# Macaron layer on 8 cores: a reordered mask, opening of the mixer and last score group, the first FFN's last tile in four parts, V in two halves

### Which function is being tuned?

```python
def _sparsify_2to4(h):                       # of every 4 neighbours keep the 2 of largest magnitude
    a = jnp.abs(h.reshape(B, S, I // 4, 4))
    _, idx = jax.lax.top_k(a, 2)
    ...
def _L0_ffn_ref(x, w_gate, w_up, w_down):
    h = silu(x @ w_gate) * (x @ w_up)            # 512 x 2048 per core
    return _sparsify_2to4(h) @ w_down
def _L0_attn_ref(x, W_q, W_k, W_v, W_o):         # 16 query heads, 4 key/value heads of 32, rotary
    ...
    scores = jnp.einsum('bhqd,bhkd->bhqk', Qr, Kr) / HEAD_DIM ** 0.5
    weights = jax.nn.softmax(scores, axis=-1)
    out = jnp.einsum('bhqk,bhkd->bhqd', weights, V_rep)
    return out.transpose(0, 2, 1, 3).reshape(b, s, d) @ W_o
x = x + 0.5 * _L0_ffn_ref(_layernorm(x), ...)
x = x + _L0_attn_ref(_layernorm(x), ...)
x = x + 0.5 * _L0_ffn_ref(_layernorm(x), ...)   # the same FFN weights as in the first line
```

### What does the change do?

In both FFNs, the first multiplication of block 1 is issued ahead of the last operation of block 0's mask instead of behind it, and in the last block the magnitudes of rows 0 and 1 are compared (both parts at once) before the fourth row has been multiplied; only rows 2 and 3 are compared behind it. In the attention part's opening, the down product of the first FFN's last tile is divided into its four rows, which stand between the turns of tiles 0 and 1; the residual addition of that tile and the clearing come later in the list; V is projected in two halves of 256 tokens, the first one ahead of the third projection. Projections 0 to 2 wait for the residual additions one by one instead of for all four. Maxima 5 and 6 come ahead of the first scores. An interleaved maximum's first pass is issued before the wait for the row maxima. In the last group of heads one scores step comes one place earlier, and the split of the previous group's outputs one unit later. The diff, without a semaphore's declaration and GpSimd's wait for both halves of V:

```diff
@@ -394,15 +395,16 @@
             wait(eng, split_by_pool, p + 1 - by_dve)
 
         FIRST_STEPS = (("down", 0), ("add", 0), ("down", 1), ("add", 1), ("norm", 0), ("down", 2), ("add", 2),
-                       ("norm", 1), ("down", 3), ("add", 3), ("clear", 0), ("turn", 0), ("norm", 2), ("turn", 1),
-                       ("turn", 2), ("norm", 3), ("project", 0), ("rotate", 0), ("turn", 3), ("load_exp", 0),
-                       ("project", 1), ("split", 0), ("rotate", 1), ("project", 2), ("split", 1), ("rotate", 2),
+                       ("norm", 1), ("last_down", 0), ("turn", 0), ("last_down", 1), ("last_down", 2), ("turn", 1),
+                       ("last_down", 3), ("norm", 2), ("add", 3), ("clear", 0), ("project", 0), ("turn", 2),
+                       ("rotate", 0), ("norm", 3), ("project", 1), ("turn", 3), ("split", 0), ("rotate", 1),
+                       ("load_exp", 0), ("v", 0), ("project", 2), ("split", 1), ("rotate", 2),
                        ("project", 3), ("split", 2), ("rotate", 3), ("project", 4), ("split", 3),
-                       ("max", 0), ("rotate", 4), ("max", 1), ("v", 0), ("max", 2), ("max", 3), ("v_turn", 0),
-                       ("max_split", 0), ("max", 4), ("max_turn", 0),
-                       ("max", 5), ("scores", 0), ("subtract", 0), ("split", 4), ("max", 6),
-                       ("scores", 1), ("subtract", 1), ("max", 7), ("scores", 2), ("subtract", 2), ("max_split", 1),
-                       ("max", 8), ("scores", 3), ("subtract", 3), ("max_turn", 1), ("project", 5), ("max", 9),
+                       ("max", 0), ("rotate", 4), ("max", 1), ("v", 1), ("max", 2), ("max", 3), ("v_turn", 0),
+                       ("split", 4), ("max_split", 0), ("max", 4), ("max_turn", 0),
+                       ("max", 5), ("max", 6), ("scores", 0), ("subtract", 0), ("max", 7),
+                       ("scores", 1), ("subtract", 1), ("max_split", 1), ("max", 8), ("scores", 2), ("subtract", 2),
+                       ("max_turn", 1), ("max", 9), ("scores", 3), ("subtract", 3), ("project", 5),
                        ("scores", 4), ("rotate", 5), ("subtract", 4))
 
         LAST_STEPS = (("out", 0), ("add_out", 0), ("out", 1), ("add_out", 1), ("out_early", 2), ("out", 2),
@@ -456,12 +458,14 @@
                     add_scores()
                     if splits:
                         found.append(("max_turn", g + 2))
+                    if j == ADDED_FROM:
+                        add_scores()
                     found.append(("value", j))
                     add_scores()
                     found.append(("sum", j))
                     if kt == TILES - 1 and g < CHUNKS - 1:
                         found.append(("normalise", g))
-                if kt == 0 and g > 0:
+                if kt == (1 if g == CHUNKS - 1 else 0) and g > 0:
                     found.append(("o_split", g - 1))
                 if j == 0:
                     found.append(("split", 5))
@@ -542,7 +546,7 @@
                 load_piece(n)
             for step, index in MIXER:
                 if step == "v_turn":
-                    sync.wait_ge(projected_v, 1)
+                    sync.wait_ge(projected_v, 2)
                     wait_split(sync, EARLY - 1)
                     for to, source in stack_copies(k_parts, k_stack, (0, 1, 0)):
                         sync.dma_start(to, source).then_inc(k_stacked, 16)
@@ -713,8 +717,8 @@
                     turned_high(1, index)
                 if step == "turn_out":
                     turned_high(2, index)
-                if step == "v":
-                    act.wait_ge(projected_v, 1)
+                if step == "v" and index == 1:
+                    act.wait_ge(projected_v, 2)
                     act.activation(o, banks[:, V_BANK, :], ACT.Copy).then_inc(v_copied, 1)
                 if step == "v_turn":
                     act.wait_ge(v_turned, 1)
@@ -787,17 +791,28 @@
                 for at in stored_parts(t) if f == 1 else (slice(0, H),):
                     dve.scalar_tensor_tensor(x[:, t, at], y[:, t, at], 0.5, x[:, t, at], ALU.mult, ALU.add).then_inc(x_added, 1)
 
+            def compare_first_pair(f):
+
+                dve.wait_ge(mag_done, 2 * (f * (BLOCKS + 1) + LAST) + parts(LAST))
+                dve.tensor_tensor(first[:, 0, :], mag[:, 0, :], mag[:, 1, :], ALU.is_ge).then_inc(first_pair_step, 1)
+                dve.tensor_tensor(top[:, 0, :], mag[:, 0, :], mag[:, 1, :], ALU.max).then_inc(first_pair_step, 1)
+                dve.wait_ge(first_pair_step, 3 * f + 2)
+                dve.tensor_tensor(mag[:, 0, :], mag[:, 0, :], mag[:, 1, :], ALU.min).then_inc(first_pair_step, 1)
+
             def compare(f, u, part):
 
 
                 at = part_columns(u, part)
-                even, odd = mag[:, 0:R:2, at], mag[:, 1:R:2, at]
+                pairs = slice(1, 2) if u == LAST else slice(0, 2)
+                even, odd = mag[:, 2 * pairs.start:R:2, at], mag[:, 2 * pairs.start + 1:R:2, at]
                 before = MASK_STEPS * part_index(f, u, part)
                 dve.wait_ge(mag_done, 2 * (f * (BLOCKS + 1) + u) + (3 + part if parts(u) == 2 else 2))
-                dve.tensor_tensor(first[:, :, at], even, odd, ALU.is_ge).then_inc(mask_step, 1)
-                dve.tensor_tensor(top[:, :, at], even, odd, ALU.max).then_inc(mask_step, 1)
+                dve.tensor_tensor(first[:, pairs, at], even, odd, ALU.is_ge).then_inc(mask_step, 1)
+                dve.tensor_tensor(top[:, pairs, at], even, odd, ALU.max).then_inc(mask_step, 1)
                 dve.wait_ge(mask_step, before + 2)
                 dve.tensor_tensor(even, even, odd, ALU.min).then_inc(mask_step, 1)
+                if u == LAST:
+                    dve.wait_ge(first_pair_step, 3 * f + 3)
                 dve.wait_ge(mask_step, before + 3)
                 dve.tensor_tensor(both[:, 0, at], mag[:, 0, at], top[:, 1, at], ALU.is_ge).then_inc(mask_step, 1)
                 dve.tensor_tensor(both[:, 1, at], mag[:, 2, at], top[:, 0, at], ALU.is_gt).then_inc(mask_step, 1)
@@ -814,6 +829,9 @@
                 dve.tensor_tensor(keep[:, 0:R:2, at], first[:, :, at], split[:, :, at], ALU.mult).then_inc(mask_step, 1)
                 dve.wait_ge(mask_step, before + 8)
                 dve.tensor_tensor(keep[:, 1:R:2, at], split[:, :, at], keep[:, 0:R:2, at], ALU.subtract).then_inc(mask_step, 1)
+                if (u, part) == (0, 0):
+
+                    gated(f, 1, 0)
                 dve.wait_ge(mask_step, before + 9)
                 pairs = keep[:, :, at].rearrange("p (a e) n -> p a e n", e=2)
                 dve.tensor_tensor(pairs, pairs, both[:, :, at].unsqueeze(2).broadcast_to((P, 2, 2, width)),
@@ -845,11 +863,10 @@
                             gated(f, u, r)
                         if r == 1 and u > 0:
                             masked_low(f, u - 1, 0)
+                        if (u, r) == (LAST, 2):
+                            compare_first_pair(f)
                     compare(f, u, 0)
                     choose(f, u, 0)
-                    if u == 0:
-
-                        gated(f, 1, 0)
                     apply(f, u, 0)
                 compare(f, LAST, 1)
                 masked_low(f, LAST, 0)
@@ -1005,12 +1022,12 @@
                         last = down_products(f, u, r, t)
                     last.then_inc(down_done, 1)
 
-            def down_tile(f, t):
+            def down_tile(f, t, rows=range(R)):
 
                 if t == 0:
                     wait_weights(pe, ffn_piece(f, LAST, 5))
                 part = t * parts(LAST) // TILES
-                for r in range(R):
+                for r in rows:
                     if t * parts(LAST) % TILES == 0:
 
                         by_pool = [a for a in range(r + 1) if a in LOW_TILES_BY_POOL]
@@ -1019,7 +1036,8 @@
                         else:
                             pe.wait_ge(hs_lo_done, low_tiles_before(f, LAST, part) + r + 1 - len(by_pool))
                     last = down_products(f, LAST, r, t)
-                last.then_inc(down_done, 1)
+                if r == R - 1:
+                    last.then_inc(down_done, 1)
 
             def ffn(f):
                 for u in range(BLOCKS):
@@ -1077,12 +1095,17 @@
             for step, index in MIXER:
                 if step == "down":
                     down_tile(0, index)
+                if step == "last_down":
+                    down_tile(0, TILES - 1, (index,))
                 if step == "turn":
                     turn(1, index)
                 if step == "v":
+                    half = slice(index * HALF, (index + 1) * HALF)
+                    if index == 0:
+                        pe.wait_ge(x_added, TILES)
                     for k in range(KC):
                         for n, (a, b) in enumerate(PASSES):
-                            last = nc.tensor.matmul(banks[:, V_BANK, :], wkv[a][:, k, P:2 * P], xt[b][:, k, :],
```

(12 more changed lines are left out.)

### Where does the old version spend its time?

How to read it: one execution, slowest core, us unless ns; L and a number is a source line. 1 busy time by engine, 2 the same in 40 slices (tenths; PEclk the granted TensorE clock), 3 DMA queues, 4 the chain that set the end, 5 groups by cost and what they waited for, 6 DMA issues and landing times.

```text
span 404.2 us, 5426 instructions; the slowest of 8 cores (402.9 to 404.2 us)
## 1 busy us (share of the span) xinstructions
PE 387.5 (96%) x2118; PEld 290.1 (72%) x2118; DVE 228.0 (56%) x335; ACT 169.3 (42%) x228; POOL 183.0 (45%) x143
## 2 busy tenths in 40 slices
PE   7899999999999989899999998999999999999996
PEld 6688788888888868574434432789878888888884
DVE  4711955935634987757565716651194683653493
ACT  1744173272164144254356576344527327114211
POOL 3558069175065363517284243224907827404032
PEclk9999999999999999989999999999999999999999
DMA  8846117246034000110114130000621613100002
GB/s 220 256 158 204 54 52 202 59 122 191 2 104 157 0 0 2 42 38 0 54 66 119 54 102 5 0 0 17 218 79 55 204 54 137 72 2 0 2 0 104
DMA packets 10553, 32.41 MB, mean 80 GB/s; under 512 B 1432, under 2 KB 1816, under 8 KB 10528
## 3 DMA queue, kind: packets, MB, share of 16 engines
q1 hardware_dynamic: 10528, 32.07, 25.4%
HBM read 29.43 MB, written 1.05 MB: 75 GB/s over the span
## 4 chain that ended last, share of the span: by engine, by line
PE 74%; DVE 16%; ACT 5%; DMA 2%; issue 2%; POOL 1%; SPq 1%; DVEq 0%; POOLq 0%
PE banks L988 37%; PE banks L996 14%; PE banks L1050 5%; PE banks L1112 4%; PE banks L1192 3%; PE banks L1175 3%; DMA stage<-weights 2%; PE banks L1064 2%; PE banks L1059 2%; DVE first L797 2%; DVE top L798 1%; DVE neg_max L898 1%; DVE mag L800 1%; DVE keep L819 1%; DVE h L826 1%
## 5 line engine op out<-in xcount | busy, mean ns | idle before, releaser
L576 POOL TENSOR_TENSOR w<-stage,w 128x1024 fp32r<-128x1024 f32 x26 | 64.8, 2518 | 47.6 <-ACT w L650 47.6
L988 PE MATMUL banks<-xt_hi,w 128*128 128x512 f32 (+1 forms) x304 | 83.6, 358 | 2.5 <-POOL w L576 1.5
L988 PE MATMUL banks<-xt_hi,wb 128*128 128x512 f32 x256 | 80.0, 390 | 0.9 <-DVE h L839 0.9
L839 DVE TENSOR_TENSOR h<-h,banks 128x512 f32<-128x512 f32 x32 | 21.9, 686 | 97.5 <-ACT h L683 97.5
L683 ACT ACTIVATE h<-banks 128x512 f32<-128x512 f32 x32 | 19.1, 597 | 118.1 <-PE banks L988 118.1
L988 PEld LDWEIGHTS banks<-xt_hi,w 128*128 128x128 f32 x304 | 54.3, 189 | 12.1 <-DVE xt_lo L781 3.4
L988 PEld LDWEIGHTS banks<-xt_hi,wb 128*128 128x128 f32 x256 | 48.1, 188 | 11.7 <-DVE h L839 1.7
L988 PE MATMUL banks<-xt_lo,w 128*128 128x512 f32 (+1 forms) x152 | 54.0, 355 | 0.0
L898 DVE TENSOR_REDUCE neg_max<-banks 128x2 f32<-128x1024 f32 x32 | 38.8, 1219 | 22.3 <-PE banks L1050 22.3
L988 PE MATMUL banks<-xt_lo,wb 128*128 128x512 f32 x128 | 49.8, 389 | 0.0
L576 POOL TENSOR_TENSOR odd<-stage,odd 128x1024 fp32r<-128x1024 f32 x8 | 21.4, 2700 | 58.9 <-ACT odd L650 58.9
(11 more groups left out here) (122 smaller groups left out, 535.4 us busy)
## 6 DMA issues: line engine op xcount, KB each, us to landing
stage<-weights SPq DMA_DIRECT2D x53, 512.0 KB, 4.2
wb<-wb SPq DMA_DIRECT2D x24, 64.0 KB, 2.0
residual<-tokens SPq DMA_DIRECT2D x4, 256.0 KB, 3.5
out<-residual SPq DMA_DIRECT2D x3, 256.0 KB, 2.1
cos<-cosines SPq DMA_DIRECT2D x1, 256.0 KB, 9.1
sin<-sines SPq DMA_DIRECT2D x1, 256.0 KB, 9.9
out<-residual SPq DMA_DIRECT2D x2, 128.0 KB, 1.8
ident<-identity SPq DMA_DIRECT2D x1, 64.0 KB, 4.9
```

The costliest lines, as they stand in the source:

```text
L576: pool.tensor_tensor(piece_home(n, 1), stage[:, n % SLOTS, :], piece_home(n, 0).bitcast(FP32), ALU.subtract).then_inc(w_lo_by_pool, 1)
L839: dve.tensor_tensor(h[u % 2][:, r, :], h[u % 2][:, r, :], gu[:, r % 2, 1, :], ALU.mult).then_inc(h_done, 1)
L988: last = nc.tensor.matmul(gu[:, r % 2, kind, at], w[a][:, k, r, :], xt[b][:, k, at], start=k == 0 and n == 0, stop=k == KC - 1 and n == 2)
```

### How fast was the old version?

| quantity | before |
|---|---|
| time, median of 3 runs | 406.3 us |
| the profiled execution's own time | 405.99 us |
| its span, first to last instruction, slowest core | 404.2 us |
| spans of the 8 cores | 402.9 to 404.2 us |
| TensorE busy (PE) | 387.5 us, 96% |
| VectorE (DVE) / ScalarE (ACT) / GpSimd (POOL) busy | 228.0 / 169.3 / 183.0 us |
| TensorE on the chain that ended last | 74% |
| VectorE / ScalarE on that chain | 16% / 5% |

### What did the forecast say?

TensorE, busy 387.5 of 404.2 us, was taken to set the end, so only its short idle stretches could be won: 2.0 + 1.0 + 0.8 + 0.9 = 4.7 us, giving 401.6 us, between 399.8 and 404.2.

### What happened to the run time?

Run time went up by 1.6%.

The changed kernel took 412.6 us (median of five runs, 411.93 to 413.71) against 406.3 us: a ratio of 1.016, 95% interval 1.0145 to 1.0176. The forecast was 401.6 us. The profiled execution took 413.16 us, with a span of 411.4 us on the slowest core; the eight spans lie between 407.9 and 411.4 us, every one above the longest of before.

The account below looks back on a forecast made before the run.

Parts of the forecast that it names:

- TensorE's wait for block 1's first multiplication: Both FFNs: with one mask operation out of VectorE's way, nearly all of this 0.9 us wait goes.
- The mask of the last block: Both FFNs: mask done over 1 us earlier, so the last down tiles' 1.3 us wait for the low part goes.
- a comparison of 1.22 us in the last block's second part: Last block's mask in the FFNs: comparing rows 0 and 1 in VectorE's idle time shortens operations like this 1.22 us one.
- The divided tile and V's first half: Attention opening: they fill TensorE's waits for the third tile's norm (0.9) and the turned tile's low half (0.7); counted 1.0 us.
- the maxima behind them: Attention part: VectorE waits 1.56 us for a product behind the whole V; with half moved, about 0.8 us comes back.
- the later split and the earlier scores: Last group: ScalarE's 0.67 us wait and 0.63 us split, TensorE's 0.92 us wait for an exponential; about 0.9 us goes.
- strongest way to a loss: Attention part: later fourth norm holds projections 2.0 us, maxima repeat the 1.56 us wait; 3.6 lost against 2.9 won, 407.0 us.
- the first term of the sum: Both FFNs: the waits for block 1's multiplication and for the low part go, together 2.0 us.

### Why was the prediction wrong?

The forecast was 401.6 us, 4.7 less than before; the kernel took 412.6 us. The main cause of the slowdown: the earlier multiplication of block 1 made TensorE arrive sooner, and that let GpSimd's weight subtractions run into VectorE's mask products of block 1. This cost 3.8 and 3.7 us in the two FFNs, where the span grew by 7.2 us in all. Made alone on the kernel before, this one move took the time from 406.5 to 414.4 us. Taken back alone from the whole change, it left 406.0 us. With the move kept and GpSimd's two subtractions held until the mask was applied, the kernel took 404.0 us.

**The step that failed: TensorE's wait for block 1's first multiplication, 0.9 us over both FFNs, was counted as time won, and what its absence would set off was put at nothing.** That wait did go, but a later wait for VectorE came in its place, and both together went from 0.9 to 5.4 us. The forecast did not ask what a TensorE that is about 0.8 us earlier would trigger in each FFN: block 2's first SiLU comes sooner, ScalarE then copies two weight pieces, and GpSimd subtracts them. VectorE's mask of block 1 does not come sooner by as much, because its magnitudes stand on ScalarE behind a weight transfer, and two of its comparisons beside earlier GpSimd work (2.1 and 3.4 us instead of 1.2 each; 2.4 and 3.4 in the changed kernel). In the kernel before, ScalarE's copy behind the transfer and the two comparisons:

```profile
63.95 1.06 ACT L650 ACTIVATE w<-stage 128x1024 fp32r<-128x1024 f32 x1 [1.23 <-DMA stage<-weights]
...
66.00 2.10 DVE L797 TENSOR_TENSOR first<-mag 128x1024 bf16<-128x1024 f32 x1 [3.50 <-ACT mag L673]
68.02 3.42 DVE L798 TENSOR_TENSOR top<-mag 128x1024 f32<-128x1024 f32 x1
```

So GpSimd moved from 1.83 to 1.07 us behind the first of four mask products. At 1.83 us the fourth had just begun; at 1.07 us the last two were still to come, and they took 2.9 us each instead of 0.68. VectorE's next multiplication came that much later, and TensorE waited 2.67 us for it. On the slowest core the granted clock then stood at half for 3 us, and the next 48 products took 12.8 us, against 11.2 on a core that kept the full clock; 48 products of the same shape with no wait ahead of them took 10.9. Per FFN that is 4.6 us lost for 0.8 won. The danger, though not its price, could be seen in the trace of before: two comparisons there were already stretched, and GpSimd's start lay within a tenth of a microsecond of the fourth product's. With the multiplication put back in the changed kernel, two of the eight cores still fell short of that margin in the second FFN: GpSimd started 1.66 and 1.76 us behind the first product, and the four took 4.70 instead of 2.50 us.

The Trainium skill, "SBUF — State Buffer", section "Who interferes with whom", says that a VectorE instruction with two inputs in SBUF contends with a GpSimd instruction that reads SBUF, and that the one issued first holds the shared ports for its whole length. The trace agrees: mask products, with both inputs in SBUF, took 2.89 and 2.85 us beside subtractions that take 2.4 us alone, while the multiplication with one input in PSUM took its usual 0.68 us in the kernel before, 0.6 us after GpSimd had started. By that rule, the order of starts decides, and a shift of 0.8 us was enough to reverse it.

**The mask of the last block was to be done over 1 us earlier, so that the last down tiles' wait for the low part, 1.3 us over both FFNs, would go.** It fell to 0.3 us. Of the second FFN's last stretch 1.15 us went, the wait with its restart. In the first FFN only 0.4 us came, by the same contention. The new early comparison of rows 0 and 1 ran beside a weight subtraction of GpSimd. The changed kernel's timeline of GpSimd and VectorE, in the first and then in the second FFN, where GpSimd has nothing to do at that time:

```profile
127.62 2.85 POOL L580 TENSOR_TENSOR wb<-stage,wb 128x1024 fp32r<-128x1024 f32 x1
...
128.14 2.88 DVE L798 TENSOR_TENSOR top<-mag 128x512 f32<-128x512 f32 x1
...
131.66 0.68 DVE L857 TENSOR_TENSOR h<-h,banks 128x512 f32<-128x512 f32 x1
...
383.38 0.69 DVE L798 TENSOR_TENSOR top<-mag 128x512 f32<-128x512 f32 x1
```

The maximum took 2.88 us instead of 0.69, and the last row's multiplication started 1 us after its SiLU had ended (130.67); in the kernel before it started with that end. The forecast also took a comparison of 1.22 us in the last block's second part for work that halving its rows would shorten. It was a comparison of 0.69 us, as the first part's is in the kernel before, lengthened beside a GpSimd subtraction; with half the rows it still took 0.96 us, beside another one.

**The divided tile and V's first half were to win 1.0 us in the attention part's opening, and the maxima behind them 0.8 us.** Nothing was won up to the first transposed maxima (27.0 us against 26.9). The waits that the divided tile was to fill shrank for the norm (0.95 to 0.36 us) but grew for the turned tile's low half (0.65 to 0.81). V's first half filled no wait, since TensorE had none ahead of the third projection; it moved 1.4 us of products from behind the maxima to in front of them. VectorE's wait of 1.56 us ahead of the third maxima fell to 0.25, as forecast, but the maxima began 1.2 us later. The new list of maxima then cost 1.2 us by the traces of two kernels that differ in it alone (13.8 and 12.6 us); their times, 406.0 and 405.0 us, point the same way with intervals that overlap.

**In the last group of heads, the later split and the earlier scores were to win TensorE's wait of 0.92 us for an exponential.** The mechanism held, for 0.5 us at most, by which the stretch around it became shorter: the wait for an exponential went, and VectorE's sum of the exponentials, which TensorE then waited 1.15 us for, took over.

The forecast had looked for its strongest way to a loss in the attention part (a later fourth norm and a repeated wait of the maxima, ending at 407.0 us). That part did lose 2.0 us up to the first value product. TensorE had no wait for the fourth norm, but the reordered maxima cost 1.2 us, so half of that way came true in part. The loss that decided lay in the first term of the sum.

### What carries over to other kernels?

Before taking a wait of the bottleneck engine away, list what its earlier arrival releases on the other engines, and compare those starts with what is running there now. Where VectorE and GpSimd both read SBUF, a sequence that just misses the other's start in the trace is a margin to be measured (here under 0.1 us, and on two cores of one kernel already gone), and it is cheap to secure: one semaphore wait on GpSimd turned 412.6 into 404.0 us, across two sets of runs. A wait of the bottleneck that grows also has to be priced with the clock that is granted behind it.

### What did the runs show of the hardware?

A VectorE product of 0.68 us took 2.9 us when it was issued 0.14 us behind the start of a GpSimd subtraction that takes 2.4 us alone; the other way round, with the product issued first, the pair of subtractions took 5.3 us instead of 4.8 and the product kept its time. After waits of 2.67 to 2.69 us in the changed kernel TensorE was granted half its clock (1.2 instead of 2.4 GHz) for about 3 us in 12 cases of 16, and kept the full clock in 4, with the same work ahead of it. On the slowest core, where it fell both times, a wait with its restart and the clock cost 4.6 us, 1.7 times its length. After the old waits of 0.45 us the clock stayed full.
